# A graph network's node stage: all sixteen blocks per phase, centring folded into weights and biases, batch sum taken with the bank copies

### What is the reference?

```python
out = tfn_features @ W_self + upd                      # upd: attention over the edges @ W_out
mu = out.mean(axis=0); var = out.var(axis=0)
bn = (out - mu) * jax.lax.rsqrt(var + EPS_BN) * gamma + beta
x = _layernorm(x + bn, axis=-1)
h = jnp.concatenate([agg, x], axis=-1)                 # agg: mean of edge features per receiver
h = relu(h @ W0 + b0); h = relu(h @ W1 + b1)
x = _layernorm(x + (h @ W2 + b2), axis=-1)
```

### What does the change do?

The batch sum is no longer a reduction of all of `o0` but a sum over 25 columns that the bank copies accumulate. `cmat` is the identity minus the matrix of 1/64. The first centring is the product of `cmat` with y, and the bias that was added ahead of it goes through `cmat` as a column of its own; the second centring goes into the weights and the bias of the network's last layer, so its product with the matrix of 1/64 and its subtraction are left out. The node loop has one pass over 16 blocks in place of two turns; block j uses bank j mod 8. One activation per block moves from ScalarE to VectorE (`h1`), and `r` is left out. Constants of the edge stage give up their place in SBUF when it ends.

```diff
@@ gather stage, ScalarE
-                                f(o0[:, cols(i, j)], banks[j][:, 0:W1C], ACT.Copy).then_inc(o0_copied, 1)
+                                f(o0[:, cols(i, j)], banks[j][:, 0:W1C], ACT.Copy,
+                                  accum_out=osum[:, bass.ds(i * G + j, 1)]).then_inc(o0_copied, 1)
@@ node stage, TensorE
-                        def turn(i):
-                            product("mean", mn, "y", "y", i)
-                            product("var", mn, "sq", "sq", i)
-                            product("z0", m0x, "x1", "x1", i)
-                            product("z1", m1, "h0", "h0", i)
-                            product("z2", m2, "h1", "h1", i)
-                            product("mean2", mn, "y2", "y2", i)
-                            product("var2", mn, "sq2", "sq", i)
+                        pe.wait_ge(centre_made, 2)
+                        pe.wait_ge(centre_made, 3)
+                        t.matmul(banks[5][:, 0:2], cmat[:, :], bcol[:, :], start=True, stop=True).then_inc(st_pe, 1)
+                        before = None
+                        def product(name, lhsT, after, src):
+                            nonlocal before
+                            for j in range(NN):
+                                wait_made(pe, after, j)
+                                if j >= 8:
+                                    wait_made(pe, READS[name], j - 8)
+                                elif before:
+                                    wait_made(pe, READS[before], j + 8)
+                                t.matmul(bank_of(j), lhsT[:, :], src(j), start=True, stop=True).then_inc(made_by["pe"], 1)
+                            before = name
+                        of = lambda k: lambda j: W(k, j)
+                        pe.wait_ge(centred_made, 4)
+                        pe.wait_ge(st_d, 7)
+                        product("cy", cmat, "y", lambda j: xp[:, ncols(j)])
+                        product("var", mn, "sq", of("sq"))
+                        product("z0", m0x, "x1", of("x1"))
+                        product("z1", m1, "h0", of("sq"))
+                        product("z2", cm2, "h1", of("dd"))
+                        product("var2", mn, "sq2", of("sq"))
@@ node stage, ScalarE
-                                f(W("r", j), xp[:, ncols(i, j)], ACT.Identity, bias=st[:, 9:10]).then_inc(SS["r"], 1)
...
+                        each_block("dd", lambda j: f(W("sq", j), W("dd", j), ACT.Square))
+                        each_block("var", lambda j: f(W("sq", j), bank_of(j), ACT.Ln, bias=epsc[:, 0:1]))
+                        each_block("lg", lambda j: f(W("sq", j), W("sq", j), ACT.Exp, scale=-0.5))
+                        each_block("s0", lambda j: f(W("sq", j), W("dd", j), ACT.Relu))
+                        each_block("dd2", lambda j: f(W("sq", j), W("x1", j), ACT.Square))
+                        each_block("var2", lambda j: f(W("sq", j), bank_of(j), ACT.Ln, bias=epsc[:, 0:1]))
+                        each_block("lg2", lambda j: f(W("sq", j), W("sq", j), ACT.Exp, scale=-0.5))
@@ node stage, VectorE
-                        ov = o0[:, :].rearrange("d (t p) -> d t p", p=P)[:, :, 0:ROWS_OK]
-                        v.tensor_reduce(st[:, 0:1], ov, AX.XY, ALU.add).then_inc(st_d, 1)
+                        v.tensor_reduce(st[:, 0:1], osum[:, :], AX.X, ALU.add).then_inc(st_d, 1)
...
+                        each_block(None, lambda j: v.scalar_tensor_tensor(
+                            out=xp[:, ncols(j)], in0=o0[:, ncols(j)], scalar=st[:, 7:8], in1=xp[:, ncols(j)],
+                            op0=ALU.mult, op1=ALU.add))
+                        dve.wait_ge(st_pe, 3)
+                        v.tensor_copy(cbias[:, :], banks[5][:, 0:2]).then_inc(st_d, 2)
+                        dve.wait_ge(st_d, 7)
+                        each_block("cy", lambda j: v.tensor_scalar(W("dd", j), bank_of(j), cbias[:, 0:1], None, ALU.add))
+                        each_block("rs", lambda j: v.tensor_tensor(W("x1", j), W("dd", j), W("sq", j), ALU.mult))
+                        each_block("z0", lambda j: v.tensor_tensor(W("dd", j), bank_of(j), eh[:, ncols(j)], ALU.add))
+                        each_block("z1", lambda j: v.tensor_scalar(W("dd", j), bank_of(j), mb[:, 1:2], 0.0, ALU.add, ALU.max))
+                        each_block("z2", lambda j: v.scalar_tensor_tensor(
+                            out=W("x1", j), in0=bank_of(j), scalar=cbias[:, 1:2], in1=W("x1", j), op0=ALU.add, op1=ALU.add))
+                        each_block("rs2", lambda j: v.tensor_tensor(W("sq", j), W("x1", j), W("sq", j), ALU.mult))
```

More of the change, by code:

```diff
@@ L116, in sem @@
             return ctx.enter_context(nc.semaphore(name))
[L119 to L126, removed]
         wout = sb("wout", [O, 2, P])
@@ L138, in gnn_kernel @@
         epsc = sb("epsc", [P, 1])
-        idx_all = sb("idx_all", [P, 2 * EC], i32)
-        ndcol = sb("ndcol", [P, EC])
         nodeh = sb("nodeh", [P, NT + 1])
@@ L151, in gnn_kernel, with eb @@
         banks = [psum[:, i * 512:(i + 1) * 512] for i in range(8)]
+        edges = ctx.enter_context(ExitStack())
+        def eb(name, shape, dt=fp32):
+            return edges.enter_context(nc.sbuf_tensor(name, shape, dt))
+        chi = eb("chi", [P, ST, KV], f32r)
+        clo = eb("clo", [P, ST, KV], f32r)
+        w1 = eb("w1", [P, 2, P])
+        b1c = eb("b1c", [P, 1])
+        w2hi = eb("w2hi", [P, KV], f32r)
+        w2lo = eb("w2lo", [P, KV], f32r)
+        b2hl = eb("b2hl", [P, KV], f32r)
+        ones = eb("ones", [P, P], f32r)
+        idx_all = eb("idx_all", [P, 2 * EC], i32)
+        ndcol = eb("ndcol", [P, EC])
         load = sem("load")
@@ L885, in _ @@
                     steps(pe, step)
+        edges.close()
         with ExitStack() as mend:
@@ L1075, in gnn_kernel @@
             parts = fs("parts", [P, 5])
+            osum = fs("osum", [P, NB])
             each = lambda name, n: [sem(f"{name}{i}") for i in range(n)]
@@ L1085, in gnn_kernel, with wait_made @@
             st_d, st_a, st_pe = sem("stats_dve"), sem("stats_act"), sem("stats_pe")
[L1086 to L1096, removed]
+            MADE = {"pe": ("cy", "var", "z0", "z1", "z2", "var2"),
+                    "act": ("sq", "lg", "rs", "h0", "sq2", "lg2", "rs2"),
+                    "dve": ("y", "dd", "x1", "s0", "h1", "dd2", "o")}
+            made_by = {e: sem(f"blocks_made_by_{e}") for e in MADE}
+            centre_made, centred_made = sem("centre_made"), sem("centred_made")
+            def wait_made(engine, name, j):
+                for e, names in MADE.items():
+                    if name in names:
+                        engine.wait_ge(made_by[e], names.index(name) * NN + (j + 1))
             with ExitStack() as fin1:
@@ L1261, in gnn_kernel @@
                 junk = f2("junk", [P, 10 * ROWS_OK], bf16)
-                work = {k: f2(f"{k}_", [P, GN, CN]) for k in ("r", "y", "dd", "sq", "lg", "rs", "x1")}
-                work |= {"y2": work["r"], "h1": work["y"], "h0": work["dd"]}
+                work = {k: f2(f"{k}_", [P, NN, CN]) for k in ("dd", "sq", "x1")}
+                cmat, m2t, cm2 = f2("cmat", [P, P]), f2("m2t", [P, P]), f2("cm2", [P, P])
+                bcol, cbias = f2("bcol", [P, 2]), f2("cbias", [P, 2])
                 W = lambda k, j: work[k][:, j, :]
-                bank_of = lambda j: banks[j][:, 0:CN]
-                def ncols(i, j):
-                    return bass.ds(i * GN * CN + j * CN, CN)
+                bank_of = lambda j: banks[j % 8][:, 0:CN]
+                ncols = lambda j: slice(j * CN, (j + 1) * CN)
+                READS = {"cy": "dd", "var": "lg", "z0": "s0", "z1": "h1", "z2": "dd2", "var2": "lg2"}
                 with nc.Block() as block:
@@ L1273, in _ @@
                     def _(sp):
-                        def turn(i):
[L1275 to L1279, removed]
+                        for j in range(NN):
+                            wait_made(sp, "o", j)
+                            sp.dma_start(out[:, ncols(j)], W("sq", j)).then_inc(y_s[j % GN], 16)
                         for j in range(GN):
@@ L1285, in _ @@
                         t = nc.tensor
[L1287 to L1294, removed]
@@ L1296, in turn @@
-                        def turn(i):
-                            product("mean", mn, "y", "y", i)
-                            product("var", mn, "sq", "sq", i)
-                            product("z0", m0x, "x1", "x1", i)
-                            product("z1", m1, "h0", "h0", i)
-                            product("z2", m2, "h1", "h1", i)
-                            product("mean2", mn, "y2", "y2", i)
-                            product("var2", mn, "sq2", "sq", i)
-                        turns_of(pe, NN // GN, turn)
+                        t.transpose(banks[7][:, 0:P], m2[:, :], idn[:, :]).then_inc(centred_made, 1)
@@ new lines, in _ @@
+                        pe.wait_ge(st_d, 1)
```

(33 more changed lines are left out.)

### What does the profiler show before the change?

How to read it: one execution, slowest core, us unless ns; L and a number is a source line. 1 busy time by engine, 2 the same in 40 slices (tenths; PEclk the granted TensorE clock), 3 DMA queues, 4 the chain that set the end, 5 groups by cost and what they waited for, 6 DMA issues and landing times. The chain is left out here.

```text
span 5047.8 us, 115383 instructions
## 1 busy us (share of the span) xinstructions
PE 4772.7 (95%) x35582; PEld 4503.5 (89%) x35582; DVE 4058.6 (80%) x5044; ACT 3414.7 (68%) x6495; POOL 3713.3 (74%) x3494
## 2 busy tenths in 40 slices
PE   7999999999999999999999999999999999998256
PEld 6999999999999999999999999999999999998143
DVE  5888888888888888888888888888888888886435
ACT  2677677677777767767777677777777777776137
POOL 3777777777777777777777777777777777774460
PEclk9999999999999999999999999999999999998578
DMA  8899999999999999999999999999999999996220
GB/s 218 202 215 210 208 210 214 208 214 210 212 207 214 213 208 213 211 210 211 211 213 211 207 216 213 216 214 214 213 216 212 214 214 216 212 213 158 91 68 26
DMA packets 693458, 1006.45 MB, mean 199 GB/s; under 512 B 120054, under 2 KB 378168, under 8 KB 693160
## 3 DMA queue, kind: packets, MB, share of 16 engines
q1 hardware_dynamic: 574856, 753.93, 65.7%
q0 software_dynamic: 112960, 242.16, 22.7%
q10 hardware_dynamic: 5600, 9.83, 0.7%
HBM read 826.64 MB, written 178.93 MB: 199 GB/s over the span
## 5 line engine op out<-in xcount | busy, mean ns | idle before, releaser
L825 PE MATMUL psum<-chi,zhi 128*128 128x256 f32 x7840 | 2316.9, 301 | 2.2 <-DVE rv L731 2.1
L535 POOL DMA_INDIRECT gq<-qtab,idxs x1568 | 1881.1, 1200 | 478.0 <-issue 475.8
L828 PE MATMUL psum<-clo,zhi 128*128 128x256 f32 x7840 | 2144.4, 282 | 0.0
L530 POOL DMA_INDIRECT gx<-in_xg,idxs x1568 | 1555.4, 992 | 465.0 <-issue 453.5
L827 PE MATMUL psum<-chi,zlo 128*128 128x256 f32 x6272 | 1768.4, 282 | 0.0
L825 PEld LDWEIGHTS psum<-chi,zhi 128*128 128x128 f32 x7840 | 1478.6, 189 | 99.3 <-issue 99.3
L828 PEld LDWEIGHTS psum<-clo,zhi 128*128 128x128 f32 x7840 | 1476.2, 188 | 0.0
L827 PEld LDWEIGHTS psum<-chi,zlo 128*128 128x128 f32 x6272 | 1183.6, 189 | 93.0 <-issue 93.0
L685 DVE TENSOR_TENSOR z<-psum,shb 128x1536 f32<-128x1536 f32 (+1 forms) x784 | 1130.5, 1483 | 126.2 <-PE psum L797 118.7
L580 ACT ACTIVATE zhi<-z 128x1536 fp32r<-128x1536 f32 (+1 forms) x784 | 993.5, 1267 | 247.9 <-DVE z L685 244.0
L710 DVE TENSOR_TENSOR zlo<-z,zhi 128x1536 fp32r<-128x1536 f32 (+1 forms) x784 | 922.2, 1217 | 0.0
(11 more groups left out here) (210 smaller groups left out, 6335.1 us busy)
## 6 DMA issues: line engine op xcount, KB each, us to landing
shb<-in_shT SPq DMA_DIRECT2D x392, 640.0 KB
shb<-in_shT SPq DMA_DIRECT2D x392, 512.0 KB
rows<-ot SPq DMA_DIRECT2D x392, 416.0 KB
e<-in_eT SPq DMA_DIRECT2D x392, 128.0 KB
drow<-rankd SPq DMA_DIRECT2D x392, 128.0 KB
gx<-in_xg,idxs POOLq DMA_INDIRECT x1568
gq<-qtab,idxs POOLq DMA_INDIRECT x1568
qtab<-qs ACTq DMA_DIRECT2D x25, 256.0 KB, 5.7
```

The costliest lines, as they stand in the source:

```text
L530: nc.gpsimd.indirect_dma_start(out=gx[:, s, k, :], out_offset=None, in_=xg[:, :], in_offset=bass.IndirectOffsetOnAxis(ap=ids[:, k:k + 1], ...
L535: nc.gpsimd.indirect_dma_start(out=gq[:, s, k, :], out_offset=None, in_=qtab[:, :], in_offset=bass.IndirectOffsetOnAxis(ap=ids[:, TC + k:T ...
L825: mm(tpb[:, k, :], zhi[:, s, j, e], chi[:, j, :], start=(j == 0), stop=False)
L828: last = mm(tpb[:, k, :], zhi[:, s, j, e], clo[:, j, :], start=False, stop=(j == ST - 1))
```

### How fast was the old version?

| | |
|---|---|
| median of 3 runs | 5025.27 us (5015.23 to 5030.12) |
| the profiled execution's own time | 5049.76 us |
| its span in the profile | 5047.8 us |
| mean granted TensorE clock over the span | 0.975 |
| busy over the span: TensorE / VectorE / ScalarE / GpSimd | 95% / 80% / 68% / 74% |
| window 4941 to 4992 us: TensorE / VectorE / ScalarE busy, clock | 40.61 / 28.12 / 38.53 us, 0.90 |
| window 4992 to 5048 us: TensorE / VectorE / ScalarE busy, clock | 40.72 / 30.36 / 40.67 us, 0.90 |

### What was predicted before the run?

The node loop was taken as a chain through TensorE, ScalarE and VectorE that drains between phases. Savings of 6.5 (statistics) + 0.7 (y not waiting) + 14.5 (loop) - 0.2 (reads) = 21.5 us gave 5003 us, between 4992 and 5014.

### What happened to the run time?

The edit hardly moved the run time (-0.36%).

| | before | after |
|---|---|---|
| median | 5025.27 us (7 runs, 5015.23 to 5030.45) | 5004.2 us (7 runs, 4998.65 to 5011.1) |
| ratio | | 0.9964, 95% interval 0.9946 to 0.9981 |
| the profiled execution's own time | 5049.76 us | 5009.93 us |
| its span | 5047.8 us | 5008.1 us |
| start of the last stage (first instruction of VectorE there) | 4919.46 us | 4900.65 us |

The kernel is faster by 21.1 us by the medians; the interval of the ratio is 9.5 to 27 us. The two profiled spans differ by 39.7 us, of which only 20.9 us lie in the last stage; the other 18.8 us were gone before it began. The profiled execution of the kernel before, 5049.76 us, was slower than all seven of its timed runs and 24.5 us over their median; that of the kernel after was 5.7 us over its own. The fourth experiment is on those 18.8 us.

The account below looks back on a forecast made before the run.

Parts of the forecast that it names:

- The statistics: In the statistics before the node loop, a sum over 25 columns replaces the 6.66 us reduction, saving 6.5 us.
- One pass: In the node loop, the chain drains twice in all instead of twice in each of two turns; loop saves 14.5 us altogether.
- one drain of the chain: Closing count for the node loop: one drain gone, with four table loads and sixteen products, within the 14.5 us saving.
- Fewer products: In the node loop, sixteen products are gone, part of 14.5 us saved; the last 56 follow one another in 37.7 us.
- The serial y phase: At the node loop's start, sixteen y take 8.9 us; the first centring product waits for the bias column's copy behind them.
- The accumulator reads of the bank copies: In the gather stage, one read behind each bank copy; copies wait for TensorE, so only the last counts, 0.2 us.
- The way to the other side: In the node loop, TensorE's clock falls in waits; all groups of eight take 8.0 us, ending at 5030 us; slower 0.04.
- The edge stage: Before the statistics and node loop: it keeps its instructions, and no saving was counted there.

Follow-up runs that it names:

- The fourth experiment: The kernel before with only ten edge-stage constants allocated last in SBUF and given up after the edge stage; ratio 1.0006, median 5027.76 us.

### Why was the prediction right?

The change was forecast to end at 5003 us; it measured 5004.2 us. The forecast saving of 21.5 us (5003.8 us, if it is taken off the median of 5025.27 us) stands beside 20.9 us in the last stage of the two traces and 21.1 us in the medians. The agreement with the trace is the firm one; that the medians agree as closely is partly luck, as the saving's 95% interval goes from 9.5 to 27 us.

**The main cause.** The gain lies in the node stage alone, 128.3 us before and 107.5 us after, and has three parts. The reduction of the whole [128, 6400] tile stood alone on the path with 6.66 us and gave way to one of 0.17 us; the statistics up to the multiplication that precedes y became 6.2 us shorter. y no longer waits for the addition on ScalarE, 0.8 us. The node loop from the first y to the last o fell from 106.2 to 91.6 us, 14.5 us. Against these stands a tail of stores that is 0.7 us longer.

In the loop TensorE was busy for 82.9 us before and 69.2 us after, so 13.7 of the 14.5 us are its busy time. Sixteen products left out are 10.7 us of that; the other 3 us are, net, products that no longer run at the half clock. TensorE's idle time fell by only 0.8 us, from 23.27 to 22.45 us: the wait for the bias column used up most of what one pass takes away in waits. With the copy of that column moved ahead of y the idle time was 16.17 us. With the loop put back into two turns of eight blocks it took 99.9 us, so one pass is worth 8.3 us when the products are already gone, and the rest of the change 6.3 us without it. The split depends on the order: with one pass in place, the sixteen products alone are worth 10.7 us.

**The statistics: right.** The forecast put a sum over 25 columns in the place of the long reduction and took off 6.5 us; 6.2 us came: a matrix product for the centred weights and its copy by ScalarE (0.28 us) now stand in front of the squares.

**One pass: right in kind.** A drain of the chain is a stretch in which TensorE has run out of blocks and the last ones pass through ScalarE and VectorE. The sum counted two drains per pass instead of two per turn (its closing words, "one drain of the chain", count too few: four became two). With the changed kernel put back into two turns, TensorE waits 7.63 us at the turn, and then takes 7.75 us for eight products that take 5.54 us at the full clock. Of the 8.3 us that one pass is worth there, 3.6 us are waits of TensorE and 4.6 us are products that ran at the half clock behind a wait (73.8 us busy against 69.2 us, for the same products). Each turn also has its own four table loads. In one pass there are four of them, 1.28 us each. On such a load the Trainium skill's page "ScalarE: Activation LUTs", section "What ACT_TABLE_LOAD costs", states about 1283 ns and a drain of about 1380 ns more for each switch. This case's trace agrees on the first and shows no second (that drain is not the drain of the chain above): the last logarithm ended at 4945.96 us and the first exponential began at 4947.27 us, 1.31 us with the load in it.

**Fewer products: right.** The sum priced the sixteen products at TensorE's pace, not as hidden work. With the second mean alone put back, in one pass, the loop took 102.3 us, 10.7 us more, and the continuous run of TensorE on the chain of waits grew from 37.87 to 48.61 us. That is 0.67 us for each of sixteen products. They come off the path because TensorE was busy for 37.85 of 37.90 us in the second half of the loop.

**The serial y phase: right, and it is the main reason why leaving out 10.7 us of products gave only 6.3 us in two turns.** The forecast held that the first centring product must wait for the copy of the bias column, which is queued behind all y. TensorE did stand idle for 8.20 us. With that copy alone moved ahead of y, the loop fell from 91.6 to 86.2 us; y then waits for the copy, so that counted from the start of the last stage the gain is 4.4 us. In two turns the same wait delayed the first product to 4.6 us after the first y, where the kernel before began 0.7 us after it: 3.9 us lost. Another 1.7 us went to the clock: the eight products behind the middle drain of the second turn took 7.33 us there, and 5.64 us at the full clock in the kernel before. Gained were 0.8 us, as no addition on ScalarE stands between the turns, and 0.5 us in the first products of the second turn. 10.7 - 3.9 - 1.7 + 0.8 + 0.5 is 6.4 us, against 6.3 us measured.

**Where the sum was off.** Its legs, counted from the first y, against the trace:

| leg ends with | forecast, us | measured, us |
|---|---|---|
| the last centring product | 22.7 | 21.5 |
| the last variance product | 33.5 | 32.4 |
| the last of sixteen multiplications | 43.8 | 42.8 |
| the last product of the loop | 82.0 | 81.3 |
| the last o | 92.3 | 91.6 |

The one leg that was mis-sized by a microsecond is the first: the first eight products were carried over at the 8.0 us that they took in the kernel before, and sixteen took 12.5 us instead of 13.4. The size is that of the clock: the first eight took about 7.1 us here, at a mean granted clock of 0.76, and 7.8 us in the kernel before, at 0.70. A second slip cancels it, by luck: the forecast counted from the start of the ScalarE pass that the loop begins with, and then took off 0.7 us again for y not waiting for that pass. The accumulator reads of the bank copies, set at 0.2 us, cost nothing that the gather stage shows (154.7 us before, 154.5 after, from the load of the node features to the last stage). The longer tail was not in the sum.

**The way to the other side did not happen.** A clock that stays low through all phases would have ended at 5030 us. The granted clock was 0.50 while VectorE made y, 0.86 over the sixteen centring products behind it, 1.00 over the sixteen variance products, 0.80 over the middle drain's multiplications and the eight products among them, and 1.00 in the run of 56. So it did fall at both waits, but it was back at 1.00 before the next group of eight. What it cost behind the middle drain was hidden: TensorE still had to wait 0.52 us until VectorE had read bank 0 for the first time.

**The edge stage is not part of it, as far as the runs can tell.** The profiles differ by 18.8 us more, before the node stage begins, most of it in the edge stage, whose instructions the change does not touch. The kernel before, with only its edge constants moved as the change moves them, ran at a ratio of 1.0006 (0.9986 to 1.0025), and its own profile reached the node stage 42 us later than the changed kernel's. Medians of 5024 and 5004.2 us, less the 128.3 and 107.5 us of the node stage, leave the same time for all that comes before it, about 4,896 and 4,897 us. The interval does not rule out a gain of up to 7 us from the new places.

### What carries over to other kernels?

A chain of phases over blocks pays its drains once per pass, and in this loop also the products that ran at a lower clock behind a wait: the second turn cost 3.6 us in waits and 4.6 us in slower products. Count passes as well as operations, and price an operation that is left out at the pace of the engine that holds the chain in that stage. When two parts of a change share a limit, put each back alone and expect their worths to depend on the order. When a small operand is needed by the first product of a phase, look at what its producer has queued ahead of it: here a copy of 0.15 us behind sixteen block operations kept another engine idle for 8.2 us. When two profiles differ by more than the stage that was changed, locate the difference in time before explaining any of it.

### What did the runs show of the hardware?

The time from the last o to the end of the span went with the number of stores that end the kernel together. With two turns, where eight blocks are stored last, it was 2.9 us before (5044.91 to 5047.8) and 2.9 us with the changed algebra in two turns (5007.14 to 5010.0). In one pass, where all sixteen stores fall into the last 10 us, it was 3.6 us after (5004.54 to 5008.1), and 3.5 and 3.6 us in the other two one-pass kernels. The DMA share in that last stretch was 0.65, at 236 GB/s. That the stores queue behind one another there fits, but no run took it apart.

A ScalarE copy from a bank with an accumulated sum appears as two instructions, 384 ns and a read of the accumulator of 195 ns. The copies came every 1.29 us with the read and without it, since they wait for TensorE anyway (0.82 us each with it, 0.91 us without).

The edge stage, which the change does not touch, varied between profiles by more than the whole gain: the last stage began anywhere from 4890.67 to 4943.06 us in six profiles, while the loop, in the one pair of profiles with the same code, repeated within 0.6 us (106.2 and 105.6).

TensorE's clock behind a wait was not the same each time. In the kernel after, the eight products behind the middle drain began at a granted clock of 1.00, had 0.50 from about 4949.5 to 4952 us and 1.00 again from 4953 us on; they took 7.33 us. In one of the two turns of the kernel before, and in one of the two of the kernel with only its constants moved, the clock stayed at 1.00, and they took 5.64 us. With the copy of the bias column ahead of y it was at 0.50 when they began.
